# First unit's row maxima per slot and kept in PSUM, second unit's operand rows by matmul, and new instruction orders

**Profile.** The page is one execution under the profiler, slowest core; times in us unless marked ns, Lnnn a source line. Parts: engine busy times, 40 slices in busy tenths (PEclk is TensorE's granted clock), DMA queues, the critical chain, the costliest instruction groups (busy, mean ns, idle before and its releaser), DMA issues.

```text
span 222.6 us, 3967 instructions; the slowest of 8 cores (219.6 to 222.6 us)
## 1 busy us (share of the span) xinstructions
PE 193.4 (87%) x1384; PEld 138.6 (62%) x1384; DVE 164.4 (74%) x450; ACT 111.4 (50%) x232; POOL 38.4 (17%) x43
## 2 busy tenths in 40 slices
PE   1768699966899999979989999999999999977784
PEld 0645574454657765646767777666867777854562
DVE  4896940299884996487899996624788779999873
ACT  3556458731778138666652345845542433533341
POOL 7428744580000000020000100000000010110100
PEclk9965555699679999999999999999999999999999
DMA  6999999568500002250100000001000000000001
GB/s 116 253 286 324 271 245 201 162 141 264 178 27 0 0 0 82 58 133 8 42 0 1 0 9 0 1 3 30 18 3 0 1 0 4 0 0 24 0 27 47
DMA packets 10139, 16.46 MB, mean 74 GB/s; under 512 B 2024, under 2 KB 7560, under 8 KB 9864
## 3 DMA queue, kind: packets, MB, share of 16 engines
q1 hardware_dynamic: 8856, 14.64, 23.8%
q10 hardware_dynamic: 1264, 1.57, 3.1%
HBM read 12.44 MB, written 2.88 MB: 69 GB/s over the span
## 4 chain that ended last, share of the span: by engine, by line
PE 50%; DVE 27%; issue 5%; DMA 5%; SPq 5%; ACT 5%; POOL 1%; ACTq 0%; DVEq 0%
PE GU L1287 15%; DVE mneg L862 9%; PE Y L1307 8%; PE OD L1238 6%; SPq L524 4%; DVE taken L894 3%; PE S L1214 3%; PE GU L1295 2%; DMA proj<-in_w_proj 2%; PE GU L1319 2%; DVE work L955 2%; DMA taken<-od_sb 2%; PE OD L1136 2%; PE S L1391 2%; ACT kmask L725 1%
## 5 line engine op out<-in xcount | busy, mean ns | idle before, releaser
L1287 PE MATMUL GU<-wgu_h,yT_split 128*128 128x512 f32 (+1 forms) x144 | 53.2, 418 | 0.3
L1307 PE MATMUL Y<-wd,work 128*128 128x256 f32 x136 | 35.1, 385 | 0.1
L862 DVE TENSOR_REDUCE mneg<-S 128x4 f32<-128x1024 f32 x27 | 32.1, 1219 | 2.4 <-PE S L1184 2.3
L1287 PEld LDWEIGHTS GU<-wgu_h,yT_split 128*128 128x128 f32 x144 | 27.6, 196 | 9.7 <-issue 2.4
L645 ACT ACTIVATE E<-S 128x1024 f32<-128x1024 f32 x30 | 29.7, 1026 | 7.5 <-PE S L1214 5.3
L1287 PE MATMUL GU<-wgu_l,yT_split 128*128 128x512 f32 (+1 forms) x72 | 28.3, 393 | 0.0
L1307 PEld LDWEIGHTS Y<-wd,work 128*128 128x128 f32 x136 | 23.9, 191 | 4.1 <-issue 0.8
L682 ACT ACTIVATE work<-GU 128x256 f32<-128x256 f32 (+1 forms) x36 | 13.4, 373 | 24.2 <-PE GU L1287 24.2
L939 DVE SCALAR_TENSOR_TENSOR work<-work,GU 128x256 f32<-128x256 f32 (+1 forms) x36 | 14.5, 402 | 12.6 <-ACT work L682 12.5
L691 ACT COPY work<-GU 128x256 f32<-128x256 f32 (+1 forms) x36 | 12.9, 362 | 21.1 <-PE GU L1295 20.7
L569 POOL TENSOR_TENSOR wgu_l<-late,wgu_h 128x1024 fp32r<-128x1024 f32 (+1 forms) x9 | 19.9, 2238 | 10.4 <-ACT wgu_h L605 10.4
(11 more groups left out here) (206 smaller groups left out, 327.3 us busy)
## 6 DMA issues: line engine op xcount, KB each, us to landing
late<-in_w_gu SPq DMA_DIRECT2D x8, 512.0 KB, 7.1
wd<-in_w_d SPq DMA_DIRECT2D x1, 2176.0 KB, 12.6
aug<-rows SPq DMA_DIRECT2D x8, 192.0 KB
late<-in_w SPq DMA_DIRECT2D x1, 1408.0 KB, 7.9
rows<-xs SPq DMA_DIRECT2D x4, 256.0 KB, 5.2
aug<-rows ACTq DMA_DIRECT2D x4, 192.0 KB
taken<-od_sb SPq DMA_DIRECT2D x24, 32.0 KB, 1.9
late<-in_w SPq DMA_DIRECT2D x1, 640.0 KB, 7.5
```

The lines of the kernel that those rows point to most:

```text
L862: dve.tensor_reduce(dst, score_buffer(u, "H", k)[:, :, :].rearrange("p v (c l) -> p v c l", c=2), AX.X, ALU.max, negate=True).then_inc(s1_ ...
L1287: ins = pe.matmul(GU[m % 2][:, 0:width], b[:, c, :], a[:, at:at + width], start=(i == 0), stop=(i == len(parts) - 1))
L1307: ins = pe.matmul(Y[:, 0:L], hT[m % 3][:, i * P:(i + 1) * P], wd[:, e, :], start=(e == 0), stop=(e == NX - 1))
```

**Starting point.**

| | before |
|---|---|
| time, median of 3 runs (lowest to highest) | 226.16 us (225.56 to 226.2) |
| the profiled execution's own time | 224.6 us |
| its span on the slowest core (all cores) | 222.6 us (219.6 to 222.6) |
| PE busy | 193.4 us, 87% |
| DVE busy | 164.4 us, 74% |
| ACT busy | 111.4 us, 50% |
| POOL busy | 38.4 us, 17% |
| DMA moved | 16.46 MB |
| granted TensorE clock, slowest core | 0.916 |

**Reference program.**

```python
# x, ctx: (64, 64, 256) float32
x = x + gamma * mha_8_heads(layernorm(x), ctx, ctx)     # heads split the 64 rows into 8 x 8; softmax over 256 columns
x = x + moe(layernorm(x))          # 16 experts of 256->128->256, top 4, plus one shared expert
x = x + mha2(layernorm(x), ctx)    # projections 64x64; scores between the 64 rows over 32 columns per head; Wo(XQ - heads)
x = x + bitlinear_ffn(x)           # ternary w1, w2 (704x256), w3 (256x704); inputs quantised to 8 bits
```

**Modification.** Unit 0's reductions write into the first 8 columns of the slot's own PSUM tile. After each slot, VectorE splits them into a high and a low part, PE transposes them into PSUM, and VectorE adds that tile onto `qaug` (rows 24 and 25). The second matmul per score tile goes, with `pick` and `mT_0`. Unit 1's operand rows are made as unit 0's are. All orders are new, with 43 idle matmuls in place of 24 for unit 0, and 12 in place of 30 for unit 3.

```diff
     "DVE": """
-    ... 0H0 1A3 0H1 2A0 0H2 0H3 0H4 0H5 0H6 0H7 0I2 2A2 0M0 2A1 3A0 2A3 1H0 1H1 1H2 1H3 0F0 ...
+    ... 0O1 0I5 0H0 0H1 0I3 0H2 0H3 1A0 0M0 0M1 0I4 1A2 0H4 0H5 1A1 2A0 0M2 1A3 0H6 0H7 1O1
+    2A2 0M3 2A1 0I2 3A0 2A3 1H0 1H1 1H2 1H3 0F0 ...
     "PE": """
-    ... 0M0 0W6 0X0 0W7 0W8 0W9 0W10 0X2 0V0 0X4 0V1 0X6 0W11 0V2 1H0 0V3 1H2 ... 1M0 2H0
-    0E0 0E1 1X0 0T0 0W22 0W23 0S0 0T1 1X2 1V0 0E2 1X4 ...
+    ... 0H0 0K0 ... 0H2 ... 0C2 0M0 0M1 0X0 1C2 0H4 0W13 0W14 0W15 1O0 0W16 0M2 0X2 0V0 0H6 0W17
+    1O1 0X4 0V1 0M3 0X6 0V2 0W18 1H0 0V3 1H2 ... 1M0 2H0 ... 2H2 ... 1X0 ... 1X2 1V0 0E0 1X4 0E1 ...
...
-                "H": lambda: [(s1_read, u, k)], "M": lambda: [(mt_copied, u, 0)],
+                "H": lambda: [(s1_read, u, k) if u or k % 2 else (mhl0_ready, 0, k // 2)],
+                "M": lambda: [(mt_copied, u - 1, 0) if u else (mt0_copied, 0, k)],
...
-                if k == 3:                                 # GpSimd
-                    pool.wait_ge(move_ready.sem, 1)
-                    pool.tensor_copy(kaug[1], max_ones[:, 0:1].unsqueeze(2).to_broadcast([P, 4, L]))
...
-            def early_rows(u, k):                          # ScalarE
-                if k < 2:
-                    send_rows(act, u, 1 - k)
-                else:
-                    fetch_rows(act, u)
...
             def head_slot(u, k):                           # VectorE
+                kept = score_buffer(u, "H", k - k % 2)[:, 0, 0:8].rearrange("p (g c) -> p g c", c=2)
+                if u == 0:
+                    if k % 2 == 1:
+                        dve.wait_ge(s1_read.sem, s1_read.at(0, k - 1))
+                    dst = kept[:, g0:g0 + 2, :]
...
+                if u == 0 and k % 2 == 1:
+                    high, low = (mhl_0[s][:, :, :, 24 + i].rearrange("p c g -> p g c") for i in range(2))
+                    chain.done(dve.tensor_copy(high.bitcast(F32R), kept))
+                    dve.tensor_tensor(low.bitcast(F32R), kept, high, ALU.subtract).then_inc(mhl0_ready.sem, 1)
...
             def maxima(u, k):
+                if u == 0:
+                    dve.wait_ge(mt0_ready.sem, mt0_ready.at(0, k))
+                    dve.tensor_tensor(qaug[0][:, k, :], qaug[0][:, k, :].bitcast(F32),
+                                      score_buffer(0, "M", k)[:, 0, 0:L], ALU.add).then_inc(mt0_copied.sem, 1)
+                    return
...
             def transposed_scores(u, k):                   # TensorE
-                if k == 0 and u == 0:
-                    pe.wait_ge(mt_copied.sem, mt_copied.at(0))
-                    pe.wait_ge(pick_ready.sem, 1)
+                if u == 0:
+                    pe.wait_ge(mt0_copied.sem, mt0_copied.at(0, s))
...
-                    if u == 0:
-                        for i in range(2):
-                            for v in range(2):
-                                r = slice(64 * i + 32 * v, 64 * i + 32 * v + 8)
-                                ins = pe.matmul(dst[i][:, v, c * L:(c + 1) * L], pick[r, s, :], mT_0[r, :],
-                                                start=False, stop=True)
```

More of the change, by code:

```diff
@@ L57 @@
+    3C0 1D17 2D17 3D2 3D17
     """,
     "ACT": """
[L59 to L66, removed]
+    0A2 0A3 0O0 0K0 0U0 0U1 0U2 1A2 0C2 0U3 0X0 0X1 1C2 1O0 1A3 0X2 0X3 0U4 2A2 0U5 0U6 0X4 0X5 0X6 2A3 0X7 0G0
+    0U7 1K0 3A2 0U8 2K0 0R2 0R3 1X0 1X1 1X2 1X3 0E0 1X4 1X5 0E1 0T0 0Q0 0T1 0E2 0Q1 0E3 1X6 1X7 0T2 0T3 0E4 1G0
@@ new lines @@
+    2X0 2X1 0T4 0E5 2X2 0E6 2X3 0T5 0T6 0E7 2X4 3A3 2X5 0E8 2X6 0T7 0T8 2X7 1R2 1R3 0C3 1E0 0Q3 2G0 1E1 1T0 0C5
+    0Q4 1E2 1T1 0C6 1E3 1T2 2C2 1E4 1T3 0Q5 1E5 1T4 1T5 1E6 1E7 1T6 1E8 2R2 1T7 2E0 3K0 2R3 0D11 1T8 0D12 0D14
+    2T0 2E1 0D16 3X0 3X1 2T1 2E2 3X2 3X3 2E3 3X4 3X5 2T2 3X6 3X7 2E4 3G0 2T3 2T4 2E5 2E6 1C3 2T5 2T6 2E7 1C5 2E8
+    3R2 2T7 1C6 3R3 2T8 3E0 3E1 0D28 3T0 3T1 3E2 3E3 3T2 3C2 2C3 3E4 3T3 2C5 3T4 3E5 2C6 3E6 3T5 3T6 3E7 1D11
+    1D12 3E8 3T7 1D14 3T8 1D16 2D11 1D28 2D12 2D14 3C3 2D16 2D28 3C5 0D24 3C6 1D24 3D11 3D12 3D14 3D16 3D28 2D24
@@ L67 @@
+    3D24
     """,
     "DVE": """
[L69 to L73, removed]
@@ L79 @@
-    3C6 2D20 2D21 2D26 3C7 2D22 2D27 3C10 3D0 3D3 3D4 3D5 3D6 3D7 1D23 3D8 3D9 1D25 2D23 3D10 3D12 3D13 3D14
-    3D15 3D16 3D17 3D28 3D18 3D19 3D20 3D21 3D22 3D26 3D23 3D27 2D25 3D25
+    0I0 0A0 0I1 0A2 0A1 0A3 0O1 0I5 0H0 0H1 0I3 0H2 0H3 1A0 0M0 0M1 0I4 1A2 0H4 0H5 1A1 2A0 0M2 1A3 0H6 0H7 1O1
+    2A2 0M3 2A1 0I2 3A0 2A3 1H0 1H1 1H2 1H3 0F0 0R0 1H4 1H5 1H6 0R1 1H7 1M0 2H0 2H1 2H2 2H3 0R4 0R5 3A2 0R2 0R6
+    0E0 0Q0 0Y0 0E1 2H4 2H5 0Y1 3A1 2H6 2H7 0E2 0Y2 0E3 0Y3 2M0 0S0 0Q3 0E4 0Y4 0Q4 0E5 0Y5 0E6 0Y6 0Q5 1F0 0E7
@@ new lines @@
+    0Y7 3A3 0E8 0Y8 1R0 1R1 0J0 0C0 1R2 0C1 1R4 1R5 1R6 1E0 1Y0 0C4 1E1 1Y1 3H0 3H1 1E2 0C6 1Y2 2F0 1E3 1Y3 0C7
+    2R0 3H2 1E4 1Y4 0C9 3H3 1E5 1Y5 3H4 3H5 1E6 2R1 0C10 1Y6 0D0 1E7 1Y7 3H6 3H7 1E8 2R2 0D3 1Y8 0D4 0D5 0D6 0D9
+    2E0 0D10 0D7 0D8 2Y0 2R4 3M0 2R5 0D12 0D13 0D14 0D15 2E1 2R6 2Y1 1J0 2E2 2Y2 2E3 1C0 2Y3 2E4 2Y4 1C1 2E5 2Y5
+    0D16 2E6 2Y6 3F0 3R0 1C4 3R1 2E7 2E8 2Y7 2Y8 1C6 3R2 3R4 3R5 3R6 3E0 3Y0 3E1 3Y1 3E2 3Y2 2J0 2C0 3E3 1C7 2C1
+    0D17 1C9 3Y3 3E4 3Y4 2C4 0D28 1C10 1D0 3E5 3Y5 2C6 3E6 3Y6 0D18 1D3 0D19 1D4 2C7 1D9 2C9 0D20 1D5 0D21 1D6
@@ L81 @@
+    0D22 1D7 1D8 0D26 2C10 2D0 3E7 0D27 3Y7 1D12 2D3 3E8 1D10 2D4 3Y8 2D5 2D6 1D13 2D7 1D14 1D16 2D9 2D10 2D8
+    1D15 3J0 3C0 2D12 3C1 2D13 2D14 2D15 2D16 1D28 1D17 0D23 3C4 1D18 1D19 2D17 2D28 1D20 1D21 2D18 3C6 1D22
+    1D26 3C7 1D27 3C10 3D0 1D23 3D3 3D4 3D5 3D6 3D7 3D8 2D19 3D9 2D20 2D21 2D26 2D22 2D27 3D10 3D12 3D13 3D14
+    3D15 3D16 0D25 3D17 3D28 1D25 3D18 3D19 3D20 3D21 3D26 3D22 3D27 2D23 2D25 3D23 3D25
     """,
     "PE": """
-    0K0 0W0 0W1 0O0 0O1 0H0 0C2 0H2 1C2 0H4 0H6 1K0 0W2 0W3 0W4 0W5 0M0 0W6 0X0 0W7 0W8 0W9 0W10 0X2 0V0 0X4 0V1
@@ L94 @@
-    3D25
+    0W0 0W1 0W2 0W3 0W4 0W5 0O0 0O1 0H0 0K0 0W6 0W7 0W8 0W9 0W10 0H2 0W11 0W12 0C2 0M0 0M1 0X0 1C2 0H4 0W13 0W14
+    0W15 1O0 0W16 0M2 0X2 0V0 0H6 0W17 1O1 0X4 0V1 0M3 0X6 0V2 0W18 1H0 0V3 1H2 0W19 0G0 0W20 1K0 0W21 0W22 0W23
+    1H4 0W24 0W25 0W26 0W27 0W28 1H6 2K0 0W29 0W30 0R1 0R3 1M0 2H0 0W31 0W32 0W33 0W34 2H2 0W35 0W36 0W37 1X0
+    0W38 0W39 0W40 0W41 0W42 1X2 1V0 0E0 1X4 0E1 1V1 2H4 0T0 1V2 0E2 2H6 0T1 0Z0 0E3 1X6 0Z1 0T2 2M0 0T3 1V3 0S0
+    0E4 0Z2 2X0 0E5 0T4 0Z3 2X2 0E6 0T5 2V0 0Z4 0T6 2X4 0E7 0E8 0Z5 2V1 2X6 0T7 0Z6 0T8 0Z7 0Z8 1R1 2V2 1R3 2V3
@@ new lines @@
+    0C3 1E0 0C4 1E1 1T0 3H0 1Z0 1E2 1T1 0C6 1E3 0C7 1T2 2C2 1Z1 1E4 3H2 1T3 1Z2 1E5 1T4 1Z3 3H4 1E6 1T5 1Z4 0C10
+    1E7 1T6 3H6 1Z5 1E8 2R1 1T7 1Z6 3K0 2E0 2R3 1Z7 1T8 0D11 3M0 2T0 0D12 0D14 2E1 1Z8 3X0 2E2 2T1 2Z0 3X2 2E3
+    3V0 3X4 2T2 2Z1 3V1 3X6 2T3 2E4 3V2 3V3 2Z2 2T4 2E5 2E6 1C3 2Z3 2T5 2Z4 1C4 2Z5 2T6 2E7 2E8 3R1 1C6 3R3 2T7
+    2T8 2Z6 3E0 3E1 2Z7 3T0 2Z8 3T1 3E2 1C7 3E3 3T2 3C2 3E4 2C3 3T3 1C10 3Z0 2C4 3T4 3Z1 3E5 2C6 3Z2 3E6 3T5 3Z3
+    2C7 3T6 3E7 2C10 3E8 1D11 3Z4 1D12 1D14 3T7 3Z5 3Z6 3T8 3Z7 3Z8 2D11 2D12 2D14 3C3 3C4 0D24 3W0 3W1 3C6 3C9
@@ L95 @@
+    3C7 3C8 3W2 1D24 3W3 3W4 3W5 3W6 3W7 3W8 3D11 3W9 3D12 3W10 3D14 0D25 1D25 3W11 2D24 2D25 3D24 3D25
     """,
@@ L150, in program @@
     o_u = out.rearrange("(u b) d l -> u (b d) l", b=UB)
-    rows = nc.dram_tensor("rows", (NU - 1, 16, DH, 3, 2, L), F32).ap()
+    rows = nc.dram_tensor("rows", (NU - 2, 16, DH, 3, 2, L), F32).ap()
     with ExitStack() as stack:
@@ L210, in program @@
         hT = [work[:, (6 + i) * L:(7 + i) * L] for i in range(3)]
-        mhl_0 = h[0].rearrange("p (c g m) -> p c g m", c=2, g=4)
+        mhl_0 = [work[:, s * L:(s + 1) * L].rearrange("p (c g m) -> p c g m", c=2, g=4) for s in range(4)]
         yT_split = sb("yT_split", [P, 4, 2, P], F32R)
         yT_h, yT_l = ([yT_split[:, 2 * i + j, :, :] for i in range(2)] for j in range(2))
-        pick = yT_split[:, 2:4, :, :].rearrange("p a c n -> p (a c) n")
-        mT_0 = yT_split[:, 0, :, :].rearrange("p c n -> p (c n)")
         E = [sb(f"E{i}", [P, 4, 2, L]) for i in range(2)]
@@ L298, in program @@
         pool_constants = sig("pool_constants")
-        IDENT_READY, MOVE_ZEROED, PROJ_ZEROED, LATE_READY, ROWS_READY = range(1, 6)
+        IDENT_READY, MOVE_ZEROED, PROJ_ZEROED, LATE_READY = range(1, 5)
         dve_constants = sig("dve_constants")
@@ L302, in program @@
         vpad_zeroed = sig("vpad_zeroed")
-        pick_ready = sig("pick_ready")
+        max_zeroed = sig("max_zeroed")
         taken_in = sig("taken_in", 8, 16)
@@ L340, in program @@
         mt_copied = sig("mt_copied")
+        mhl0_ready = sig("mhl0_ready", 4)
+        mt0_ready = sig("mt0_ready", 4)
+        mt0_copied = sig("mt0_copied", 4)
         s2_ready = sig("s2_ready", 8)
@@ L441, in send_rows @@
             eng.wait_ge(ready.sem, ready.at(u))
-            eng.dma_start(rows[u - 1, :, :, first:second + 1:second - first, side, :].rearrange("h r c l -> (h r) c l"),
+            eng.dma_start(rows[u - 2, :, :, first:second + 1:second - first, side, :].rearrange("h r c l -> (h r) c l"),
```

(120 more changed lines are left out.)

57 lines of the change are left out of this document (17 added, 40 removed).

**After the run.** The kernel now needs 3.2% more time.

The time rose from 226.16 us to 232.99 us (lowest to highest 232.81 to 233.84), a ratio of 1.032 with a 95% interval of 1.029 to 1.036.

The account below looks back on a forecast made before the run. PE was taken as the limit from the experts' start. Eleven us of VectorE idle less 4 of added work gives about 7; less 2.5 lost leaves 4.5, so 226.2 - 4.5 is 221.7 us, range 217.0 to 226.2.

Parts of the forecast that it names:

- VectorE's idle stretch would fill: Before unit 1's first reduction, unit 0's exponentials and values fill VectorE's idle time; reductions come at most about 7 us earlier.
- The prices named: VectorE's added front work: four splits about 1.5 us, four additions about 1.3 more, operand copy 1.22; roughly 4 us.
- priced by VectorE's copy alone: In the front, unit 1's operand rows were charged as one VectorE operand copy of 1.22 us.
- only 2.5 us would be lost: Expert start now behind unit 1's maxima trip and first values, PE waiting with idle matmuls: some 2.5 us of gain lost.
- From the experts on PE is the limit: From the experts' start at 58.2 us PE is the limit, busy 31.17 of the next 31.80 us.
- The way to the other side: Unit 0's four slots each pay 3 us waiting through three PSUM buffers; experts start later, 228 us; slower overall: 0.12.

**Why the prediction was wrong.**

It forecast 221.7 us, faster by 4.5; measured were 232.99 us, slower by 6.8. The main cause that the runs show is that unit 1's operand rows are made by matmul. That part alone, put into the kernel before in its own orders, made it 3.6% slower (3.1 to 4.2), which is as much as the whole change costs (3.2%, 2.9 to 3.6); unit 0's maxima by slot alone cost 0.7% (0.3 to 1.1). In the new orders the two parts could not be told apart: there the loss shows as a first expert that begins 11.0 us later, with only 4.1 us more of PE's work behind it.

- **VectorE's idle stretch would fill, so that unit 1's reductions come 7 us earlier: the first step that failed.** They come 0.7 us earlier (40.3 against 41.0 us, mean of the cores). The prices named were right: splits of two operations at 0.17 us, additions of 0.42, an operand copy near 1.2; and the idle time was 12.6 us of 14.0, more than the 11 that the sum used. What was left out is that this stretch was not room but waiting for PE. In the part up to that reduction PE is 2.8 us less not busy and loses 2.9 us less to the clock, but 3.0 more us go to idle matmuls and 2.0 more to work. The four slots begin 3.5, 9.4 and 7.4 us apart, where the work of one is about 3.3 us on VectorE. The trace shows what PE did ahead of the late ones: unit 1's projections from 20.46 to 23.39 us, ahead of the third slot's scores, and 2.08 us of operand matmuls ahead of the fourth's, with the granted clock at 0.65 on the mean of that stretch (18.5 to 41.3 us). That its fixed order and the three buffers, one of them held until a slot's split, set these gaps is read from the trace; no run took it apart.
- **Unit 1's operand rows were priced by VectorE's copy alone, 1.2 us: a term mis-sized.** Alone in the orders of before they cost 3.6%, as said above, and both parts together 3.8% (3.4 to 4.1). The trip through DRAM that they replace held up next to nothing there: PE waited for its data 0.3 to 0.9 us on three cores and not on the other five. In its place stand 16 matmuls (2.4 us at full clock, up to 4.2 at half), a copy on ScalarE of 1.1 us and one on VectorE of 1.2, in the stretch where the engines take turns. With this part alone the copy of unit 0's maxima came 3.8 us later; 2.1 of them are a VectorE instruction that met GpSimd's subtraction, on every core. Some 70 us on, a wait of PE for VectorE had grown from 1.2 to between 2.4 and 3.1 us, and in the 10 us behind it the granted clock was 0.51 to 0.54 on six cores and 0.84 on two, where it had been 1.00. So much of the cost lies in where the steps stand; no other place was tried in those orders.
- **In the new orders as much is lost, but its parts are not settled.** Four kernels have the maxima by slot: in the orders of before it took 227.99 us with the rows through DRAM and 234.42 with the operand matmuls, and in the new orders 236.25 and 232.99. So each of the two, the operand matmuls and the new orders, comes with a loss without the other, and the losses do not add up. The 236.25 us are no price of the orders alone, as ScalarE, which sends the rows, stood idle there for 7.3 us ahead of unit 0's first exponentials. Starting the experts earlier did not help: with the first two ahead of unit 1's transposed scores the kernel took 237.56 us, and PE from the first expert to the last was 9.1 us not busy and lost 6.0 us to the clock (4.3 and 0.9 after the change); with the orders of before from there on it took 235.13 us (4.8 and 5.2). Without the twelve idle matmuls ahead of the first expert nothing changed (232.67 us).
- **From unit 1's first reduction to the experts only 2.5 us would be lost: far too small, and the larger miss.** That stretch grew from 15.4 to 27.1 us, 11.7 more. The experts were to start 4.5 us earlier and start 11.0 later; of these 15.5 us, 9.2 lie here and 6.3 in the first step. Most of it stands between unit 1's last reduction and the first expert, 12.6 us in place of 3.0: PE lost 5.1 of them to the clock (0.6 before), and 3.4 each went to idle matmuls (none before) and to work (1.2 before). Ahead of that, one addition on VectorE took 2.55 us beside GpSimd's subtraction instead of 0.48. That it holds up the stretch is not shown: in a kernel with the last weight cast earlier (230.07 us) the addition took 0.48 us on two cores, which still needed 13.9 and 13.4 us from unit 1's first to its last reduction, and 2.6 us on four cores, which needed 13.9.
- **From the experts on PE is the limit: right.** It was busy 30.50 of the 31.00 us behind their start on the slowest core. So the late start went on to the end, less what had been done ahead of it: the part from the experts on is 3.1 us shorter, with 2.4 us less work.
- **The way to the other side was named, at 228 us, with a chance of 0.12 for slower**: four slots that pay 3 us each for taking turns, so that the 7 us are gone. The gaps between them paid 0.2, 6.1 and 4.0 us (3.5, 9.4 and 7.4 against 3.3), and the time came out 5 us above it.

**What to carry to other kernels.**

An idle stretch on one engine is room only if no other engine sets its length: ask what each new step waits for on the other engines, at the clock that they have there. Work that replaces a transfer is a gain only where something waited for the transfer (here 0.9 us at most); price it on all engines, also by what it delays. Where PE is near its limit, a longer wait can cost more afterwards than it lasted: here a wait that grew by 1.9 us was followed by 10 us at a granted clock of 0.55, in which 4.5 us were lost. And a busy PE is not yet a working one: split its time into idle matmuls, loss to the clock and work before a busy share is read as a limit.

**What was not expected of the hardware.**

VectorE's addition of two tensors in SBUF waited out GpSimd's subtraction. VectorE's row before the change, and GpSimd's row after it, are

```profile
49.74 0.48 DVE L897 SCALAR_TENSOR_TENSOR xr<-taken,gamma_b,xr 128x256 f32<-128x256 f32 x1
```
```profile
49.58 2.37 POOL L559 TENSOR_TENSOR wgu_l<-late,wgu_h 128x1024 fp32r<-128x1024 f32 x1 [2.44 <-ACT wgu_h L595]
```

and after it VectorE's addition runs from 49.67 to 52.23 us (2.56 us; 0.48 before, with GpSimd idle), that is 0.28 us past the end of the subtraction at 51.95. The same showed on an input subtraction that took 2.57 us in the kernel with both parts in the old orders (0.41 where GpSimd was idle), and, with one input in SBUF, on a copy that took 2.33 us with the operand rows alone (0.19 before). The reductions from PSUM took 1.2 us beside it as without. The Trainium skill, GPSIMD Engine Reference, section Specifications, says that GpSimd shares its SBUF interfaces with VectorE, with contention where, among other cases, VectorE's instruction has two SBUF inputs; the addition and the input subtraction here agree, and the cost seen is the rest of GpSimd's instruction.
